# A written-out end for the last three batches of a two-branch cross-attention kernel

**Profiler page.** One profiled execution on the slowest core, in us unless ns is written; L12 is line 12 of the kernel. 1 busy time (PEld: TensorE's weight loads), 2 busy tenths in 40 slices (PEclk: granted clock), 3 DMA queues, 4 the chain that ended last, 5 costly groups with the idle time before them and its releaser, 6 DMA issues.

```text
span 232.0 us, 6889 instructions
## 1 busy us (share of the span) xinstructions
PE 207.8 (90%) x1562; PEld 192.6 (83%) x1562; DVE 190.8 (82%) x1149; ACT 170.0 (73%) x561; POOL 154.4 (67%) x263
## 2 busy tenths in 40 slices
PE   1948989999999999999999999999999999988433
PEld 1647879998898999999999999999999999977222
DVE  5753778796979798998979897989798979998862
ACT  2063978897978798897969797988888888975000
POOL 5611003649596868788796969696969696979650
PEclk9976999999999999999999999999999999999955
DMA  5405433465355545373736353646454553533030
GB/s 150 124 18 154 104 101 66 124 172 142 104 160 143 149 132 163 87 206 82 204 80 186 104 172 99 167 119 158 132 152 144 145 149 106 143 87 85 1 100 14
DMA packets 46348, 28.57 MB, mean 123 GB/s; under 512 B 7897, under 2 KB 43898, under 8 KB 46330
## 3 DMA queue, kind: packets, MB, share of 16 engines
q1 hardware_dynamic: 46330, 28.38, 44.6%
HBM read 11.11 MB, written 1.52 MB: 54 GB/s over the span
## 4 chain that ended last, share of the span: by engine, by line
PE 61%; DMA 9%; DVE 8%; POOL 7%; ACT 6%; issue 4%; SPq 3%; DVEq 0%; POOLq 0%; ACTq 0%
PE main_ps L746 11%; PE main_ps L748 11%; PE probsT_ps L723 10%; PE pa L686 9%; DMA main_rhs<-g_stage 6%; PE score_ps L706 6%; PE pb L732 5%; POOL rnorm L429 3%; PE pb L758 3%; PE pa L765 2%; ACT probs L497 2%; DVE junk L608 2%; PE pa L775 2%; SPq L324 1%; PE pb L695 1%
## 5 line engine op out<-in xcount | busy, mean ns | idle before, releaser
L497 ACT ACTIVATE probs<-score_ps,negmax 128x124 f32<-128x124 f32 x320 | 93.3, 413 | 0.7 <-DVE negmax L628 0.6
L608 DVE CUSTOM_DVE_ANT_0 junk<-main_ps,probs 128x124 f32<-128x124 f32 x320 | 78.0, 281 | 2.3 <-PE main_ps L748 1.5
L746 PE MATMUL main_ps<-main_rhs,probsT 124*128 124x137 f32 x320 | 65.1, 284 | 1.5 <-DVE small L610 1.4
L748 PE MATMUL main_ps<-main_rhs,probsT 124*128 124x137 f32 x320 | 63.3, 279 | 0.0
L429 POOL TENSOR_TENSOR rnorm<-clamped,exponent 128x20 f32<-128x20 f32 (+1 forms) x16 | 54.8, 3427 | 1.1 <-DVE clamped L556 1.1
L628 DVE TENSOR_REDUCE negmax<-score_ps 128x4 f32<-128x496 f32 x80 | 53.1, 664 | 0.0
L466 ACT ACTIVATE probsT<-probsT_ps 124x512 f32<-124x512 f32 x80 | 51.1, 639 | 2.8 <-PE probsT_ps L723 2.0
L746 PEld LDWEIGHTS main_ps<-main_rhs,probsT 124*128 124x128 f32 x320 | 48.9, 190 | 3.5 <-issue 2.6
L748 PEld LDWEIGHTS main_ps<-main_rhs,probsT 124*128 124x128 f32 x320 | 48.7, 188 | 0.0
L723 PE MATMUL probsT_ps<-ident_sb,probs 128*124 128x128 f32 x320 | 48.2, 273 | 0.0
L723 PEld LDWEIGHTS probsT_ps<-ident_sb,probs 128*124 128x124 f32 x320 | 38.4, 139 | 5.2
(11 more groups left out here) (91 smaller groups left out, 339.2 us busy)
## 6 DMA issues: line engine op xcount, KB each, us to landing
main_rhs<-g_stage SPq DMA_DIRECT2D x16, 660.0 KB, 4.1
vrep<-vip_d SPq DMA_DIRECT2D x16, 320.0 KB, 3.5
k_diag<-k_stack SPq DMA_DIRECT2D x60, 64.0 KB, 2.1
ctxT_sb<-ctxT SPq DMA_DIRECT2D x16, 124.0 KB, 2.6
xT_sb<-xT SPq DMA_DIRECT2D x16, 80.0 KB, 2.0
xn_sb<-xn SPq DMA_DIRECT2D x16, 80.0 KB, 2.0
out<-out_sb SPq DMA_DIRECT2D x16, 80.0 KB, 1.7
k_diag<-k_stack SPq DMA_DIRECT2D x60, 16.0 KB, 2.0
```

The costliest lines, as they stand in the source:

```text
L497: last = act.activation(probs[p][:, h, :], score_ps[(p * G + g) % 2][:, j * TOK:j * TOK + T], ACT.Exp, bias=negmax[p][:, h:h + 1])
L608: dve.tensor_tensor_reduce(junk[:, 2 * r + a, :], u, probs[wb][:, h, :], 1.0, 0.0, ALU.mult, ALU.add, norm2[wb][:, h:h + 1])
L746: pe.matmul(main_ps[r][:, 0:MAIN], probsT[mp][:, 2 * r, :], blk[:, RW - MAIN:RW], start=True, stop=True)
L748: pe.matmul(main_ps[r][:, MAIN:2 * MAIN], probsT[mp][:, 2 * r + 1, :], blk[:, 0:MAIN], start=True, stop=True).then_inc(s_main, 1)
```

**Starting point.**

| | us |
|---|---|
| median of three runs | 233.81 |
| lowest and highest | 233.21, 235.36 |
| the profiled execution | 234.08 |
| its span, first to last instruction | 232.0 |
| busy in the span: PE, DVE, ACT, POOL | 207.8, 190.8, 170.0, 154.4 |
| mean granted share of PE's clock | 0.958 |

**Reference program.**

```python
q, k_t, v_t = heads(x @ W_q), heads(text @ W_k), heads(text @ W_v)
probs_t  = softmax(q @ k_t.T * scale)                    # over 124 text tokens
text_out = probs_t @ v_t
qsem     = l2norm(probs_t @ text)                        # 256 wide, one for each head and query
sem      = qsem @ l2norm(image).T
fused    = q @ k_ip.T * scale + 0.5 * sem                # over 4 image tokens
probs_ip = softmax(fused) * spatial_mask[query]
out      = (text_out + probs_ip @ v_ip) @ W_out + b_out + x
```

**Change tried.** The windows end with window 15. What windows 16 to 18 did is written out by hand for each engine, with tiles and semaphores of its own:

- The image part of batches 13, 14 and 15 no longer forms probs_ip @ v_ip. For each of the three batches a matrix vw = (V_ip spread over heads) @ W_out of 80 x 160 is made on PE. The projection of a batch adds up three matmuls: two halves of the transposed text output with W_out (the bias row with them), and the transposed 80 columns of image probabilities with vw.
- At the start, PE makes V_ip of the three batches transposed (four small matmuls in window -1), DVE copies it out (window 0, ahead of the third group's scores), and POOL spreads it with a mask of heads (three products) and fills the three tailT tiles with ones (window 0). SP loads the mask. SP no longer loads vrep for batches 13 to 15.
- PE turns batch 13 (text output and probabilities) right behind the transposition of the last batch's fourth group. The matmuls for vw stand behind the last main matmul.
- POOL, behind window 15, makes fused of batch 14 and then the pow of batch 15 in three parts of 12, 4 and 4 heads. Text outputs, centred, sums, reciprocals and probabilities of batches 14 and 15 and fused of batch 15 move to DVE; Exp and the copies of transposed tiles are on ACT.
- stats of batch 15 write tiles of their own, in three parts, and the final sums of the three batches lie in three banks.

The loop's steps are the same; stats, norms, transposes, mains and transposed become functions that both the windows and the written-out end call.

```diff
 NPAIR = H // 2
-PARTED = 3
+PARTED = (0, 3, 4, 5)
+TAIL = 3
+LAST = B - TAIL
 SCALE = float(D) ** -0.5
...
-                                 bass.AP(vip_d.tensor, vip_d.offset + (b - 2) * (NIP * C),
-                                         [[0, S], [1, NIP * C]])).then_inc(s_vrep_in[p], 16)
+                    if w is None or w - 2 < LAST:
+                        wait(sp, s_ipout, 3 * (b - 4) + 1)
+                        sp.dma_start(vrep[p][:, :, :, :].rearrange("s m h d -> s (m h d)"),
+                                     bass.AP(vip_d.tensor, vip_d.offset + (b - 2) * (NIP * C),
+                                             [[0, S], [1, NIP * C]])).then_inc(s_vrep_in[p], 16)
                 if has(w, ahead=1):
 
...
             windows(sp, window)
-            for p in range(2):
-                sp.wait_ge(s_store[p], 16 * (B // 2))
+            sp.dma_start(tail_xn[:, :], xn[B - 1]).then_inc(s_tail_xn_in, 16)
+            sp.wait_ge(s_final, LAST)
+            sp.dma_start(xn_sb[0][:, :], xn[B - 2]).then_inc(s_xn_in[0], 16)
+            sp.wait_ge(s_final, LAST + 1)
+            sp.dma_start(out[LAST], out_sb[1][:, :]).then_inc(s_store[1], 16)
+            sp.wait_ge(s_final, LAST + 2)
+            sp.dma_start(out[LAST + 1], out_sb[0][:, :]).then_inc(s_store[0], 16)
+            sp.wait_ge(s_final, LAST + 3)
+            sp.dma_start(out[LAST + 2], tail_out[:, :]).then_inc(s_tail_store, 16)
+            sp.wait_ge(s_store[0], 16 * (B // 2))
+            sp.wait_ge(s_store[1], 16 * (B // 2 - 1))
+            sp.wait_ge(s_tail_store, 16)
 
         @block.gpsimd
...
+                if w == 0:
+
+                    for k in range(TAIL):
+                        pool.memset(tailT[k][:, :, :], 1.0).then_inc(s_tail_fill, 1)
+                    pool.wait_ge(s_hmask_in, 16)
+                    pool.wait_ge(s_vipT, 1)
+                    for k in range(TAIL):
+                        pool.tensor_tensor(vspread[:, k, :, :].rearrange("p x (h m) -> p x h m", m=NIP),
+                                           vipT_sb[:, :, k, :].unsqueeze(2).broadcast_to([CH, 2, H, NIP]),
+                                           hmask_sb[:, :, :].unsqueeze(3).broadcast_to([CH, 2, H, NIP]),
+                                           ALU.mult).then_inc(s_vspread, 1)
 
             windows(pool, window)
+
+            pool.wait_ge(s_rnorm, B - 1)
+            num = bass.AP(small[0], 0, [[NPAIR * SMALL, S], [SMALL, NPAIR], [SMALL - NIP, 2], [1, NIP]])
+            pool.tensor_tensor(fused[:, :, :].rearrange("s (r a) m -> s r a m", a=2), num,
+                               per_head(rnorm, NIP), ALU.mult).then_inc(s_fuse, 1)
+            pool.wait_ge(s_fuse, 2 * (B - 2) + 1)
+            pool.wait_ge(s_ipstage, B - 1)
+            pool.tensor_tensor(fused[:, :, :], fused[:, :, :], ip_stage[:, :, :], ALU.add).then_inc(s_fuse, 1)
+            for k in range(3):
+                heads = slice(HG * PARTED[k], HG * PARTED[k + 1])
+                pool.wait_ge(s_tail_stats, 3 * (k + 1))
+                pool.tensor_tensor(tail_rnorm[:, heads], tail_clamped[:, heads], exponent[:, heads],
+                                   ALU.pow).then_inc(s_tail_rnorm, 1)
 
...
+            def turned(k, lo, hi, bank):
+
+                act.activation(tailT[k][0:CH, lo:hi, :], bank[0:CH, lo * S:hi * S].rearrange("c (a s) -> c a s", s=S),
+                               ACT.Copy).then_inc(s_tail_T, 1)
+
+            act.wait_ge(s_tail_fill, TAIL)
+            transposed(B * G - 2, 0)
+            act.wait_ge(s_tail_tr, 1)
+            turned(0, 0, 3, pa)
+            transposed(B * G - 1, 1)
+            act.wait_ge(s_tail_centred, 1)
+            act.activation(tail_exp[0][:, :, :], tail_centred[0][:, :, :], ACT.Exp).then_inc(s_tail_exp, 1)
+            act.wait_ge(s_vw_mm, 1)
+            act.activation(vw_sb[:, :, :].rearrange("p k c -> p (k c)"), pb[0:CH, 0:TAIL * C], ACT.Copy).then_inc(s_vw, 1)
+            act.wait_ge(s_tail_tr, 2)
+            turned(1, 0, 2, score_ps[0])
+            act.wait_ge(s_tail_tr, 3)
+            turned(2, 0, 2, score_ps[1])
+            act.wait_ge(s_tail_tr, 4)
+            turned(1, 2, 3, score_ps[0])
+            act.wait_ge(s_tail_centred, 2)
+            act.activation(tail_exp[1][:, :, :], tail_centred[1][:, :, :], ACT.Exp).then_inc(s_tail_exp, 1)
+            act.wait_ge(s_tail_tr, 5)
+            turned(2, 2, 3, score_ps[1])
...
-                        if w is not None and w >= B:
-                            ip_output(dve, b, p, i)
+                    if g == 2 and w == 0:
+
+                        dve.wait_ge(s_vipT_mm, 1)
+                        dve.tensor_copy(vipT_sb[:, :, :, :].rearrange("p x k m -> p (x k m)"),
+                                        main_ps[0][0:CH, 0:2 * TAIL * NIP]).then_inc(s_vipT, 1)
...
+            tiles = (tail_guard, tail_rden, tail_clamped)
+
+            def text_out(n, dst, denom):
+
+                v_sum = bass.AP(small[n], NIP + 1, [[NPAIR * SMALL, S], [SMALL, NPAIR], [D, 2], [1, D]])
+                per = denom[:, :].rearrange("s (r a) -> s r a", a=2).unsqueeze(3).broadcast_to([S, NPAIR, 2, D])
+                dve.tensor_tensor(dst[:, :].rearrange("s (r a d) -> s r a d", a=2, d=D), v_sum, per,
+                                  ALU.mult).then_inc(s_tail_text, 1)
+
+            def over_image_tokens(k):
+
+                dve.wait_ge(s_tail_exp, k + 1)
+                dve.tensor_reduce(tail_sum[:, :], tail_exp[k][:, :, :], AX_X, ALU.add).then_inc(s_tail_chain, 1)
+                dve.wait_ge(s_tail_chain, 2 * k + 1)
+                dve.reciprocal(tail_rip[:, :], tail_sum[:, :]).then_inc(s_tail_chain, 1)
+                dve.wait_ge(s_tail_chain, 2 * k + 2)
+                dve.scalar_tensor_tensor(out=tail_probs[k][:, :, :], in0=tail_exp[k][:, :, :], scalar=smask_sb[:, 0:1],
+                                         in1=tail_rip[:, :].unsqueeze(2).broadcast_to([S, H, NIP]), op0=ALU.mult,
+                                         op1=ALU.mult).then_inc(s_tail_probs, 1)
+
+            norms(B, 0, 0)
+            norms(B, 0, 1)
+            dve.wait_ge(s_norm, NPAIR * (B - 1) + PG * PARTED[1])
+            stats(1, PARTED[0], PARTED[1], tiles, s_tail_stats, 0)
+            norms(B, 0, 2)
+            dve.wait_ge(s_norm, NPAIR * (B - 1) + PG * PARTED[2])
+            stats(1, PARTED[1], PARTED[2], tiles, s_tail_stats, 3)
+            dve.wait_ge(s_fuse, 2 * (B - 1))
+            dve.tensor_reduce(ipmax[:, :], fused[:, :, :], AX_X, ALU.max).then_inc(s_ipmax, 1)
+            dve.wait_ge(s_ipmax, B - 1)
+            dve.tensor_tensor(tail_centred[0][:, :, :], fused[:, :, :],
+                              ipmax[:, :].unsqueeze(2).broadcast_to([S, H, NIP]), ALU.subtract).then_inc(s_tail_centred, 1)
+            norms(B, 0, 3)
+            dve.wait_ge(s_norm, NPAIR * B)
+            stats(1, PARTED[2], PARTED[3], tiles, s_tail_stats, 6)
+            dve.wait_ge(s_attn, LAST)
+            text_out(0, text[0], rden)
+            dve.wait_ge(s_tail_stats, 9)
+            text_out(1, tail_text, tail_rden)
+            dve.wait_ge(s_const_in, 16 * 2)
+            over_image_tokens(0)
+
+            num = bass.AP(small[1], 0, [[NPAIR * SMALL, S], [SMALL, NPAIR], [SMALL - NIP, 2], [1, NIP]])
+            per = tail_rnorm[:, :].rearrange("s (r a) -> s r a", a=2).unsqueeze(3).broadcast_to([S, NPAIR, 2, NIP])
+            dve.wait_ge(s_tail_rnorm, 3)
+            dve.tensor_tensor(tail_fused[:, :, :].rearrange("s (r a) m -> s r a m", a=2), num, per,
+                              ALU.mult).then_inc(s_fuse, 1)
+            dve.wait_ge(s_fuse, 2 * (B - 1) + 1)
+            dve.tensor_tensor(tail_fused[:, :, :], tail_fused[:, :, :], ip_score[1][:, :, :], ALU.add).then_inc(s_fuse, 1)
+            dve.wait_ge(s_fuse, 2 * B)
+            dve.tensor_reduce(tail_max[:, :], tail_fused[:, :, :], AX_X, ALU.max).then_inc(s_ipmax, 1)
+            dve.wait_ge(s_ipmax, B)
+            dve.tensor_tensor(tail_centred[1][:, :, :], tail_fused[:, :, :],
+                              tail_max[:, :].unsqueeze(2).broadcast_to([S, H, NIP]), ALU.subtract).then_inc(s_tail_centred, 1)
+            dve.wait_ge(s_tail_mm, 1)
+            dve.wait_ge(s_xn_in[1], 16 * (B // 2 - 1))
+            dve.wait_ge(s_store[1], 16 * (B // 2 - 2))
+            dve.tensor_tensor(out_sb[1][:, :], pa[:, 0:C], xn_sb[1][:, :], ALU.add).then_inc(s_final, 1)
+            over_image_tokens(1)
+            dve.wait_ge(s_tail_mm, 2)
+            dve.wait_ge(s_xn_in[0], 16 * (B // 2))
+            dve.wait_ge(s_store[0], 16 * (B // 2 - 1))
+            dve.tensor_tensor(out_sb[0][:, :], probsT_ps[0][:, 0:C], xn_sb[0][:, :], ALU.add).then_inc(s_final, 1)
+            dve.wait_ge(s_tail_mm, 3)
+            dve.wait_ge(s_tail_xn_in, 16)
+            dve.tensor_tensor(tail_out[:, :], probsT_ps[1][:, 0:C], tail_xn[:, :], ALU.add).then_inc(s_final, 1)
...
+                        if w == -1:
+                            pe.wait_ge(s_kip, 2)
```

(89 more changed lines are left out.)

136 lines of the change are left out of this document (83 added, 53 removed).

**Outcome.** The edit saved 2.8% of the run time.

| | before | after |
|---|---|---|
| median, us | 234.24 | 228.12 |
| all times, us | 233.21 to 235.36 | 226.43, 227.82, 228.41, 228.42 |
| ratio, 95% interval | | 0.972, 0.966 to 0.979 |
| profiled execution, its span, us | 234.08, 232.0 | 228.41, 226.5 |
| drain: start of the pow of batch 14 to the end of the span, us | 23.44 | 15.62 |

The change is faster, by 2.8% where 3.2% were forecast (226.3). The time lies in the range, 1.8 us above the point. The reason for the difference is not in the part that was changed. Ratios leave out executions more than 1.5% above the fastest of their kernel, and so does the 225.70: two of the six executions of the repetition took 533.9 and 728.37 us.

The account below looks back on a forecast made before the run. PE bounds the loop; a serial 21.7 us drain that no engine fills follows. Drain steps to 222.2, store 2.12, plus 0.2 give 224.5 span; plus 2.08 minus 0.27 is 226.3 us; range 225.8 to 228.7, widened to 224.5 to 229.4.

Parts of the forecast that it names:

- PE turns batch 13 early: Three transpositions on PE behind that of group 3, ahead of group 2's matmuls: 0.33 us on the path.
- First pow: POOL's first pow of batch 15 runs from 213.8 for 2.28 to 216.1; pows of 4 heads take 1.00 each.
- DVE's unknown size: DVE's 128x80 two-input steps in the drain had no row: 0.2 us each, bounds 0.11 and 0.33; six on the path.
- The last product's steps: After batch 15's softmax: transposition 0.3, ACT copy 0.28, matmul 0.3, add 0.33; 1.35 us with hand-overs, to 222.2.
- Set-up: Added work at the start on PE, POOL and SP mostly fits into idle time; 0.1 us added.
- The clock: PE's clock stays full in the drain, until 220; half clock would add 0.6 us.
- Blocking: Rival: DVE's two-input SBUF steps wait for POOL's pow to end in the drain; 229.2 us, chance 0.08.
- The loop's pace: Rival: batches at 12.63 or 12.02 us; none slow gives 224.5, all eleven slow 231.1; worse pace has chance 0.09.

Follow-up runs that it names:

- the repetition: The changed kernel again with nothing edited, against the kernel before: 225.70 us median, ratio 0.962 (0.956 to 0.968).

**Why the prediction held, and where it was off.**

The forecast held for its own reason, the drain: the sum had 224.5 - 208.56 = 15.94 us for it, and 15.62 were measured. With every time of the sum displaced by the 2.32 us of the late start, the steps compare like this:

| step | sum + 2.32 | measured | off |
|---|---|---|---|
| first pow of batch 15 starts | 216.1 | 215.75 | -0.35 |
| last pow ends | 220.5 | 220.37 | -0.15 |
| texts done | 220.3 | 219.75 | -0.5 |
| softmax of batch 14 done | 221.1 | 220.54 | -0.55 |
| centred of batch 15 done | 222.0 | 221.51 | -0.5 |
| softmax of batch 15 done | 223.2 | 222.73 | -0.45 |
| last add done | 224.5 | 224.37 | -0.15 |
| end of the span | 226.8 | 226.5 | -0.3 |

- **PE turns batch 13 early**: put on the path with 0.33; wrong. The three start at 213.04, while the results of the transposition (to 213.20) are still on their way, and the matmuls of group 2 follow its end by 0.17 us instead of 0.06; putting the turn elsewhere changed nothing. I had added up durations of steps that overlap.
- **First pow**: right. A pow of 4 heads takes 1.02; the line through 8, 12 and 20 heads gave 1.00. Only the last one waited 0.35 us for its stats.
- **DVE's unknown size**: 128x80 with two inputs took 0.23 to 0.24, and 0.30 for the product with a scalar from memory; 0.2 was put, inside the bounds of 0.11 and 0.33. What it cost is hardly seen: from the texts to the centred of batch 15 the sum had 1.75 us, and 1.76 were measured.
- **The last product's steps**: too short by 0.3. A transposition at 0.31 was right, but the last matmul took 0.54, not 0.3. The trace lists it as x2: one fp32 product is two records. So the x4 of the earlier trace rows are two products, where I had read four. This 0.3 too little and the 0.33 too much for the turn of batch 13 nearly cancel, which is luck.
- **Set-up**: 0.1 was put; the run with the set-up alone shows no cost.
- **The clock**: right. It stayed full to PE's last matmul, and the experiment with V_ip's product on DVE shows what the other case costs. That the six matmuls for V_ip times W_out are what held it was argued; the runs show the clock falling where they are fewer and PE waits longer, not which of the two decides.
- **Blocking** fell: stats and centred start at 217.08 and 217.62, in the middle of POOL's pows from 215.75 to 219.00, and take 0.17 and 0.24. So the rule in the Trainium skill's page "SBUF — State Buffer" (Who interferes with whom) is not borne out for pows here either.
- **The loop's pace** was the rival that came nearest: nothing of the change, but 2.3 us between two profiles. I had put it into the loop; it sits in the start. The forecast took the start of one profile as the start of the kernel, though the cause of its scatter (ACT waiting for a copy) stood in a row, and though the three times of before already lay 2.15 us apart. That 228.12 still lies within the sum's own 225.8 to 228.7 is luck too: that room was made for unknown sizes, and the start used it up.

What stays open: why the second copy of main_rhs takes 4.1 to 4.4 us in some profiles and 5.9 or 6.1 in others. Whether the set-up makes the late copy likelier can't be told: it is late in five of the eight profiles with the set-up and in none of the two without. The run with the set-up alone shows no cost in the time. Why PE waits for the small transfer of k_split in some profiles only stays open too.

**What to carry to other kernels.**

Judge a change at the end of a kernel by the length of that end, from the last step that both versions share, and the whole time only beside it: here the start scattered by more than most parts of the change are worth. A drain is shortened by taking work off the one engine that it hangs on, and it is worth checking in the trace that PE's clock is not lost by it. Where the times of a kernel scatter by a per cent, look for a tile of which there is only one and whose release hangs on a transfer; a second one removed that wait here and brought 2.8 us in the changed kernel and 3.8 in the kernel before.

**What the runs showed of the hardware.**

- The same copy of 660 KB, issued at the same place (26.2 to 26.5 us), landed after 4.1 to 4.4 us in five of ten profiles for the second batch and after 5.9 to 6.1 us in the other five; the median over all batches of a profile is 4.1 or 4.2.
- A late operand can cost twice where it lets PE run dry: after 1.75 us of idle time PE took 0.67 instead of 0.40 us for a product, at a mean granted clock of 0.59. It need not: in two other profiles PE was idle for 1.73 and 1.79 us at the same place, and the clock stayed at 1.00.
- POOL's pow of 4, 8, 12 and 20 heads on 128 partitions took 1.02, 1.64, 2.28 and 3.54 us, about 0.16 a head and 0.36 at none. A two-input step of DVE on 128x80 took 0.24 us beside such a pow (217.62) and 0.23 to 0.24 beside none.
